# Attention layers: the order of softmax steps among the groups of segment sums

### Which function is being tuned?

```python
h = (x @ W).reshape(N, H, C)
al_s = (h * a_src).sum(-1)
al_d = (h * a_dst).sum(-1)
e = jax.nn.leaky_relu(al_s[src] + al_d[dst], SLOPE)
m = jax.ops.segment_max(e, dst, num_segments=N)
ex = jnp.exp(e - m[dst])
denom = jax.ops.segment_sum(ex, dst, num_segments=N)
alpha = ex / (denom[dst] + 1e-16)
out = jax.ops.segment_sum(alpha[:, :, None] * h[src], dst, num_segments=N)
```

### What does the change do?

On PE the logits of chunk c + 1 go behind the sums of the first group of chunk c, and `keep_src_terms` on ACT goes behind the one-hots of that step. In chunks of more than two groups the carries go behind the second tile of group 2 instead of behind the whole group, the shift on DVE goes from group 3 to group 2, and the weights, the rescale factor and `put` go from group 4 to group 3. In the four layers without `build` the destination terms are made a few tiles in each group instead of all at once. `at_group(pos, n)` is `min(int(pos * n), n - 1)`.

```diff
@@ VectorE
-                            if nxt and q == at_group(0.6, n):
+                            if nxt and q == at_group(0.4, n):
                                 sm.shift_steps(v, c + 1)
@@ TensorE
-                    def dst_terms(c):
+                    def dst_terms(c, groups):
...
-                        if nxt:
-                            logits(c + 1)
                         for q in range(n):
                             if c >= 0:
                                 for i in range(4):
                                     segment_sum(c, 4 * q + i)
+                                    if nxt and n > 2 and i == 1 and q == at_group(0.4, n):
+                                        sm.carries(pe, c + 1)
+                            if nxt and q == 0:
+                                logits(c + 1)
...
                             if nxt and q == at_group(0.2, n):
                                 sm.row_ends(pe, c + 1)
-                            if nxt and q == at_group(0.4, n):
+                            if nxt and n <= 2 and q == at_group(0.4, n):
                                 sm.carries(pe, c + 1)
...
-                            if nxt and q == at_group(0.8, n):
+                            if nxt and q == at_group(0.6, n):
                                 sm.weights(pe, c + 1)
                                 sm.rescale_factor(pe, c + 1)
-                            if ahead and q == at_group(0.8, n):
-                                dst_terms(c + 2)
+                            if ahead:
+                                if not build:
+                                    dst_terms(c + 2, share(c + 2, q, n))
+                                elif q == n - 1:
+                                    dst_terms(c + 2, range(SIZES[c + 2] // 4))
@@ ScalarE
-                        if nxt:
-                            keep_src_terms(c + 1)
                         for q in range(n):
                             if c >= 0 and T0[c] // 4 + q + 1 < NT // 4:
                                 onehot_group(T0[c] // 4 + q + 1)
+                            if nxt and q == 0:
+                                keep_src_terms(c + 1)
...
                             if nxt and q == at_group(0.6, n):
                                 sm.exps(a, c + 1)
-                            if nxt and q == at_group(0.8, n):
                                 put(c + 1)
-                            if ahead and q == at_group(0.8, n):
+                            if ahead and q == n - 1:
                                 keep_dst_terms(c + 2)
```

More of the change, by code:

```diff
@@ L969, in lines @@
                                   start=True, stop=True).then_inc(lines_in.h, 1)
-                    def dst_terms(c):
[L973 to L983, removed]
+                    def dst_terms(c, groups):
+                        for q in groups:
+                            blocks = values.take(T0[c] // 4 + q)
+                            if q == 0:
+                                if build:
+                                    pe.wait_ge(oe_done.h, oe_done.at(last_group(c)))
+                                else:
+                                    pe.wait_ge(odt_in[c % 2], omarks[c])
+                                if c >= 2:
+                                    pe.wait_ge(ad_kept.h, ad_kept.at(c - 2))
+                            for i in range(4 * q, 4 * q + 4):
+                                ins = pe.matmul(psA[c % 2][:, i * NP:(i + 1) * NP], ODT[c % 2][:, i, :],
+                                                Vp[:, ds(blocks[i % 4], 1), 0:NP].rearrange("p a q -> p (a q)"), start=True, stop=True)
+                            if q == SIZES[c] // 4 - 1:
+                                ins.then_inc(ad_done.h, 1)
                     def logits(c):
@@ L1013, in _ @@
                         lines(0)
-                    dst_terms(0)
+                    dst_terms(0, range(SIZES[0] // 4))
                     for c in range(-1, NCH):
```

### Where does the old version spend its time?

How to read it: one execution, slowest core, us unless ns; L and a number is a source line. 1 busy time by engine, 2 the same in 40 slices (tenths; PEclk the granted TensorE clock), 3 DMA queues, 4 the chain that set the end, 5 groups by cost and what they waited for, 6 DMA issues and landing times. The chain is left out here.

```text
span 5442.3 us, 75869 instructions
## 1 busy us (share of the span) xinstructions
PE 3342.7 (61%) x19122; PEld 2692.3 (49%) x19122; DVE 3223.6 (59%) x11361; ACT 1964.7 (36%) x5172; POOL 3461.8 (64%) x3528
## 2 busy tenths in 40 slices
PE   4878447777477774566636666466655666754445
PEld 4877435555354443445525555355544555533334
DVE  7766548888566765445554455344575877733334
ACT  5222158877344443344424444244441222210000
POOL 0777757775377772777547774777727777047773
PEclk9887668877778886555555556555565666555555
DMA  6333254543244441222222222322223333111112
GB/s 244 110 105 107 71 127 126 127 124 89 85 127 124 124 109 50 81 77 77 52 66 81 78 77 53 85 82 77 75 33 131 125 126 123 31 43 53 53 53 36
DMA packets 296425, 492.01 MB, mean 90 GB/s; under 512 B 118151, under 2 KB 202070, under 8 KB 290759
## 3 DMA queue, kind: packets, MB, share of 16 engines
q0 software_dynamic: 125952, 291.63, 21.2%
q1 hardware_dynamic: 170055, 195.53, 11.0%
HBM read 398.14 MB, written 88.83 MB: 89 GB/s over the span
## 5 line engine op out<-in xcount | busy, mean ns | idle before, releaser
L1005 PE MATMUL bank<-ring,O 128*128 128x264 f32 (+2 forms) x4400 | 1314.0, 453 | 391.7 <-DVE acc L903 362.4
L903 DVE TENSOR_TENSOR acc<-acc,bank 128x264 f32 (+2 forms) x2200 | 754.4, 343 | 1057.9 <-PE bank L1005 846.0
L1005 PEld LDWEIGHTS bank<-ring,O 128*128 128x128 f32 x4400 | 954.9, 277 | 672.0 <-DVE acc L903 519.6
L1051 ACT ACTIVATE Otmp<-iota_f,meta 128x128 bf16<-128x128 f32 x2200 | 694.3, 387 | 0.0
L844 POOL DMA_INDIRECT ring<-table_l0b,meta x440 | 453.5, 1031 | 260.8 <-POOLq L1635 127.0
L1356 POOL DMA_INDIRECT ring<-table_l,meta x440 | 415.9, 945 | 307.0 <-ACTq L1345 173.3
L889 DVE TENSOR_TENSOR ring<-ring 128x256 f32<-128x256 f32 (+1 forms) x1100 | 566.6, 524 | 68.1 <-ACT ring L1078 63.9
L844 POOL DMA_INDIRECT ring<-table_l1a,meta x440 | 437.1, 993 | 225.6 <-issue 126.2
L1171 POOL DMA_INDIRECT ring<-table_l,meta x440 | 421.6, 958 | 245.6 <-issue 131.3
L844 POOL DMA_INDIRECT ring<-table_l0c,meta x440 | 427.5, 972 | 230.3 <-issue 124.9
L844 POOL DMA_INDIRECT ring<-table_l0a,meta x440 | 450.6, 1024 | 190.0 <-issue 120.9
(11 more groups left out here) (349 smaller groups left out, 6816.5 us busy)
## 6 DMA issues: line engine op xcount, KB each, us to landing
ODT<-dst_onehots SPq DMA_DIRECT2D x105, 640.0 KB, 4.0
sorted_edges<-padt SPq DMA_DIRECT2D x20, 1452.0 KB, 30.7
ring<-sorted_edges SPq DMA_DIRECT2D x21, 1320.0 KB, 5.9
evr<-in_edge_attr SPq DMA_DIRECT2D x51, 512.0 KB
ring<-table_l,meta POOLq DMA_INDIRECT x880
dst_onehots<-ODT SPq DMA_DIRECT2D x21, 640.0 KB, 3.9
ring<-table_l0a,meta POOLq DMA_INDIRECT x440
ring<-table_l0b,meta POOLq DMA_INDIRECT x440
```

What stands on the lines that cost most here:

```text
L903: v.tensor_tensor(a, a, psS[t % 3][:, 0:WS], ALU.add).then_inc(ac_done.h, 1)
L1005: pe.matmul(psS[t % 3][:, 0:WS], O[gq % 3][:, i % 4, :], ring[:, slot(c, i), 0:WS], start=True, stop=True).then_inc(sg_done.h, 1)
L1051: ins = a.activation(tmp[:, i, :], iota_f[:, :], ACT.Abs, scale=-1.0, bias=e_ld[:, t + i:t + i + 1])
```

### How fast was the old version?

| what | value |
|---|---|
| median of 3 runs | 5436.32 us (5435.8 to 5437.84) |
| the profiled execution: own time | 5444.0 us |
| its span | 5442.3 us |
| PE busy | 3342.7 us (61%) |
| DVE busy | 3223.6 us (59%) |
| ACT busy | 1964.7 us (36%) |
| POOL busy | 3461.8 us (64%) |
| mean granted TensorE clock | 0.66 of full speed |
| gathers of the five layers (line 844), first to last issue, us from the start | 726.1-1313.7, 1441.7-2027.9, 2125.4-2685.8, 2778.5-3348.3, 3406.8-3976.2 |

### Did it help?

Slower: a run takes 1.8% more time than it did.

The changed kernel took 5532.02 us (median; 5529.93 to 5535.83) against 5436.06 us before: a ratio of 1.018, 95% interval 1.0162 to 1.0197. It is 96 us slower. The profiled execution has a span of 5528.2 us and a mean granted TensorE clock of 0.64, against 5442.3 us and 0.66.

What follows compares the result with a forecast made beforehand. The prediction took GpSimd's gathers to bound the attention layers' steady part. Tails 19.5 us plus border gaps 4 us gave 23.5 us, less 2.5 us for scans: 21 us gained, so 5415 us (5401 to 5428).

Steps and rivals of the forecast that it cites:

- The step that failed: Steady part of the attention layers: GpSimd's gathers bound it, at least about 26 us a full chunk, so mid-layer order costs nothing.
- The tail of each layer: From landing of a layer's last full chunk to its last sums: one group less, 3.5 or 4.5 us, 19.5 in all.
- The idle gaps at chunk borders: PE's idle time between chunks: shorter by about 0.8 us a layer through earlier carries, shift and put, 4 us in all.
- later scans: VectorE's scans wait for later logits while PE soon runs out of banks: a loss of 2.5 us.
- the spread destination terms: Destination terms made a few tiles in each group in layers without build: worth nothing.
- The rival that the prediction named: Three light layers: VectorE's work falls on gathers differently, mean gather up 25 ns, 33 us, 5448 us; slower given 0.06.

### Why was the prediction wrong?

The prediction said 5415 us (5401 to 5428), with 0.79 on faster; the kernel took 5532 us, 96 us (1.8%) more than before.

**The step that failed: GpSimd was said to bound the attention layers in their steady part, and so the order of the steps in mid-layer to cost or give nothing.** That GpSimd bounds them holds in four of the five layers. It was taken from the short waits of GpSimd and from a TensorE wait of 6.69 us in the last layer. In the first layer, l0a, which also builds one-hots and masks, ScalarE had waited for gathered rows in 2 chunks of 23 (7.5 us in all), against all 23 (133.8 us) in l1b, and VectorE and ScalarE were 82% busy there. Its loop was already slower than the gathers: it took 27.4 us a chunk, and ScalarE's copy of the gathered source terms fell from 2 to 23 us behind the gathers over the layer. GpSimd was hardly held up because the ring of three chunks took in that lag. With the change a chunk took the loop 31.7 us; after eight chunks the ring was full, GpSimd waited up to 9.5 us for segment sums, and the gathers of l0a stretched from 587.6 to 659.3 us. With the old order put back in l0a alone the kernel took 5453.7 us, so 78 of the 96 us arose there.

**The main cause is the weights, rescale factor and `put` one group forward, in l0a.** With these alone put back at group 4 the kernel took 5463.0 us instead of 5532.0, and the gathers of l0a took 606.2 us instead of 659.3: 53 of the 72 us. At group 4 TensorE's transposes and small products had run after all sums of the chunk, beside some 4 us of masks on VectorE, where they cost little. At group 3 they stand ahead of the last four sums, and VectorE, which then has its additions, the masks and the first weighing (the product of the next chunk's gathered rows with their weights) still to do one after the other, sat idle for 2.32 us at one chunk border looked at, while TensorE waited 1.65 us for the exponentials and then worked 1.1 us on them. From its last addition of group 3 to the first weighing of the next chunk VectorE took 11.5 us in the changed kernel and 8.1 us with the weights back at group 4, and the rest of a chunk hardly differed. The prediction had counted these earlier steps as a gain of 4 us. Getting the weights earlier brought l0a nothing, since the masks still had to be made before the first weighing. Of the 53 us, 15 hang on TensorE's wait for exponentials that stand in ScalarE's program behind one-hots: with the exponentials in front of them the gathers of l0a took 644.6 us. The other 38 us are the steps' place itself and what comes with it; the granted clock in that layer also fell, from 0.78 to 0.73 over its gathers, and with weights back at group 4 it was 0.77. Whether the lower clock adds to the idle time or only follows it was not separated.

**The logits behind the first group are not the cause.** I believed so at first, since TensorE's logits no longer overlap the masks. With only that move the kernel took 5439.9 us against 5435.1 (ratio 1.001, 1.0001 to 1.002) and l0a's gathers took 591.8 us. With the logits back in front and the rest kept it still took 5508.5 us, though that is 24 us less than with the whole change, so beside the other moves the later logits cost more than alone. Between the 591.8 us and the 606.2 us lie the earlier carries and shift, some 14 us; that they cause this was not tried by themselves. In the trace TensorE waits 1.6 us a chunk for the carries (34.4 us, 21 times), which it reaches before VectorE has made them.

**The tail of each layer was to lose one group, 19.5 us in all: the mechanism was right in three layers, the size a third too large.** With the logits alone moved the five tails were 14.2 us shorter. In l0b, l1a and l1b they gave 5.3, 3.4 and 3.1 us, near the forecast 4.5, 3.5 and 3.5; in l0a and l0c 0.7 and 1.7 us, against 4.5 and 3.5. That l0a gives nothing fits its lag, since TensorE does not wait there for the last rows; for l0c no run shows the reason. In the whole change the tail of l0b became 5.5 us shorter and the other four together 3.5 us longer (l0a's alone 7.8 us longer).

**The idle gaps at chunk borders were to shrink, by 4 us in all: missed.** In l1b the idle time of TensorE before the first sums of the last chunk went from 0.70 to 1.48 us: the weights came earlier, but the weighing, which stands behind the additions of group 4 in VectorE's program, did not. TensorE waited for VectorE's weighing in 20 chunks of that layer, 26.0 us in all. Two further terms, 2.5 us lost to later scans and nothing for the spread destination terms, were not tried alone.

**The rival that the prediction named was the second cause.** It let the gathers of the light layers grow by 25 ns, 33 us in all. In l1a and l1b they grew by 30 and 28 ns (993 to 1023, 992 to 1020), 25 us; in l0c they stayed at 968 against 972. With VectorE's weighing nearly taken out of l1a and l1b every gather took 946 ns in the mean. So the length of a gather hangs on when VectorE weighs. The earlier weights have no part in it: with them back at group 4 the means were still 1017 and 1021 ns. In l1a a gather of 1.9 to 2.0 us came back 18 times in the changed kernel, mostly 26 to 27 us apart (3205.8, 3232.4, 3259.2, 3286.0 us), once a chunk, against 2 such gathers before. A likely reason, not tried, is that the wait for the gathered rows keeps the two engines in step.

The wins of l0b and l0c (12.3 us), the losses of l1a and l1b (21.1 us) and of l0a (79.5 us) add up to 88 us; the two profiled spans lie 86 us apart, the medians 96, and the difference of 10 us is not located.

### What carries over to other kernels?

Read the slack of every stage by itself. An engine that is never held up does not show that the others keep up, as long as a buffer takes in their lag; the waits for its output, and how far the use of its output trails behind it, show how much room there is. A step that is moved earlier helps when what uses it waits for nothing else; if not, it only pushes back what stood in its place. Before moving work on one engine, ask what the pacing engine would be doing at the old place and at the new one, and look for the place where it has work of its own.

### What did the runs show of the hardware?

A gather issued by GpSimd takes 0.94 to 0.95 us in the median, and up to 2.0 us when VectorE multiplies rows of the ring, both inputs in SBUF, in the meantime: 61 of 165 such gathers were over 1.0 us in layer l1a before, 79 of 144 after. Additions that read one input from PSUM (L903) did nothing of the kind: in l1a 102 gathers before and 103 after met such additions and no weighing, and none of them was longer than 1.0 us. The Trainium skill, page "SBUF — State Buffer", section "SBUF: two separate sides", says that VectorE and GpSimd share a port pair which is taken for a whole instruction, by a VectorE operation with two SBUF inputs among others, the latter only against a GpSimd operation that reads SBUF. The traces agree for the weighing. They show the length of the gathers alone and not the port. A gather that met neither weighing nor addition but scans, the shift or other small steps of VectorE, several of which read two inputs from SBUF as well, was in no case over 1.0 us in l1a (27 gathers before, 30 after). In l0b, whose shift has two operations more, 18 of the 255 gathers that met no weighing took over 1.0 us before the change, 1.08 us at most, 16 of them beside the shift; after it none of 271 did.

The effect depends on the phase. The number of weighings is the same in each of these runs, and the mean gather of l1a was 993, 1003, 1004 and 1023 ns, by the order of the steps alone.
